# First attention of a two-layer transformer kernel: loops written out, key stores moved up, the short last key slice moved ahead

## What was changed

The loops over batches are written out on ScalarE, VectorE and TensorE. On the sync queue the stores of key heads 0 and 1 are issued ahead of the first two pieces of feed-forward weights. The last key slice (65 keys) of head 3 is computed before the third slice; for the second token tile the softmax weights are turned with the group of 65 keys first, and both value products begin with it, with a wait for each group in place of one for all. TensorE does the first slice of scores between the 65-key products of heads 0 and 1, and VectorE takes two pieces of feed-forward weights before the low half of the second of them.

```diff
--- before.py
+++ after.py
@@ -510,12 +510,13 @@
         TB, PB = 4, 6
         NG = -(-KT0 // 4)
 
-        t_order = [("ln", q) for q in range(QT)] + [("p", q, g) for q in range(QT) for g in range(NG)]
+        LAST_FIRST = [NG - 1] + list(range(NG - 1))
+        t_order = [("ln", q) for q in range(QT)] + [("p", 0, g) for g in range(NG)] + [("p", 1, g) for g in LAST_FIRST]
         tj = {name: n for n, name in enumerate(t_order)}
         TJ = len(tj)
         p_order = [("k", 0, 0), ("k", 1, 0), ("k", 0, 1), ("k", 1, 1), ("q", 0), ("q", 1), ("k", 0, 2), ("k", 1, 2)]
         p_order += [("q", 2), ("q", 3), ("c", 0), ("k", 0, 3), ("k", 1, 3)]
-        p_order += [("k", h, j) for h in (2, 3) for j in range(4)] + [("pv", 0), ("pv", 1)]
+        p_order += [("k", 2, j) for j in range(4)] + [("k", 3, j) for j in (0, 1, 3, 2)] + [("pv", 0), ("pv", 1)]
         p_order += [("v", kt) for kt in range(KT0)]
         pj = {name: n for n, name in enumerate(p_order)}
         PJ = len(pj)
@@ -619,10 +620,10 @@
                     sp.wait_ge(M["nat_lo"], (b + 1) * KT0)
                     for j in range(3):
                         load_context(sp, M, ctx4, b + 1, j)
+                key_store(b, 0)
+                key_store(b, 1)
                 ffn_weights(b, 0)
                 ffn_weights(b, 1)
-                key_store(b, 0)
-                key_store(b, 1)
                 ffn_weights(b, 2)
                 key_store(b, 2)
                 ffn_weights(b, 3)
@@ -789,9 +790,8 @@
                 exps(b, 1, (0, 1))
                 keys_hi(b, 3, (1,))
                 exps(b, 1, (2, 3))
-                keys_hi(b, 3, (2, 3))
-                for g in range(NG):
-                    probs_hi(b, 1, (g,))
+                keys_hi(b, 3, (3, 2))
+                probs_hi(b, 1, LAST_FIRST)
                 for kt in range(KT0):
                     if kt % 4 == 0:
 
@@ -807,9 +807,8 @@
 
             act.wait_ge(M["wv_loaded"], 16)
             nc.scalar.activation(K["wv"][:, 0], M["wv_raw"][:, :, :], ACT.Copy, scale=SW).then_inc(wv_hi, 1)
-            with act.Fori(0, NB - 1) as b:
-                batch(b, True)
-            batch(NB - 1, False)
+            for b in range(NB):
+                batch(b, b < NB - 1)
 
         @block.vector
         def _(dve):
@@ -835,7 +834,7 @@
                     n = pj["k", h, j]
                     dve.wait_ge(p_hi, p_hi_at(b, "k", h, j))
                     lo(kst[:, h % 2, 1, o:o + w], pbank(n)[:, 0:w], 1.0 / SW, kst[:, h % 2, 0, o:o + w], p_free[n % 2])
-                if j == 3:
+                if j == (2 if h == 3 else 3):
 
                     dve.wait_ge(p_free[n % 2], b * (PJ // 2) + n // 2 + 2)
                     dve.sem_inc(k_staged, 1)
@@ -949,11 +948,11 @@
                 nc.vector.tensor_scalar(cc[:, :], pbank(n)[:, 0:QT], SQ / math.sqrt(D) / SX, M["c0"][:, 0:1],
                                         ALU.mult, ALU.add).then_inc(p_free[n % 2], 1)
                 keys_lo(b, 0, (3,))
-                keys_lo(b, 1, (3,))
                 if sums:
                     thresholds()
                     ffn(b, 0)
                 ffn(b, 1)
+                keys_lo(b, 1, (3,))
                 maximum(b, 0, 0)
                 maximum(b, 0, 1)
                 maximum(b, 0, 2)
@@ -968,10 +967,9 @@
                         ffn(b, 3)
                 row_sum(b, 0, chain)
                 bias(b, 1, 3, chain)
-                keys_lo(b, 3, (1, 2, 3))
+                keys_lo(b, 3, (1, 3, 2))
                 ffn(b, 4)
-                for g in range(NG):
-                    probs_lo(b, 1, (g,))
+                probs_lo(b, 1, LAST_FIRST)
                 attended(b, 0)
                 ffn(b, 5)
                 row_sum(b, 1, chain)
@@ -1013,7 +1011,7 @@
             dve.wait_ge(wv_hi, 1)
             lo(K["wv"][:, 1].rearrange("p c n -> p (c n)"), M["wv_raw"][:, :, :].rearrange("p c n -> p (c n)"), SW,
                K["wv"][:, 0].rearrange("p c n -> p (c n)"), wv_lo)
-            with dve.Fori(0, 2) as b:
+            for b in range(2):
                 batch(b, True, magnitudes)
             batch(2, True, ternary, sums=True)
             batch(NB - 1, False, ternary)
@@ -1059,7 +1057,7 @@
 
             def turn(b, q, groups):
                 for g in groups:
-                    if g == 0:
+                    if g == (LAST_FIRST if q else range(NG))[0]:
 
                         pe.wait_ge(s_free, 4 * (b * QT + q + 1) + 4)
                     out = t_take(b, "p", q, g)
@@ -1069,17 +1067,15 @@
                                                    K["id32"][:, :])
                     last.then_inc(t_ready, 1)
 
-            def weights_taken(b, q):
-                for g in (NG - 1, NG - 2):
-                    n = tj["p", q, g]
-                    pe.wait_ge(t_free[n % 2], b * (TJ // 2) + n // 2 + 2)
-
-            def attend(b, q, tiles, out):
-                for kt in tiles:
+            def attend(b, q, g, out):
+
+                n = tj["p", q, g]
+                pe.wait_ge(t_free[n % 2], b * (TJ // 2) + n // 2 + 2)
+                for kt in CUT_TILES[g]:
                     r = rows(kt)
                     last = mm3(nc, out, [pT[0:r, s, kt, :] for s in range(2)], [nat[0:r, s, kt, :] for s in range(2)],
-                               kt == 0, kt == KT0 - 1)
-                if tiles[-1] == KT0 - 1:
+                               kt == CUT_TILES[LAST_FIRST[0]][0], kt == CUT_TILES[LAST_FIRST[-1]][-1])
+                if g == LAST_FIRST[-1]:
                     last.then_inc(p_ready, 1)
 
             def query(b, i):
@@ -1122,23 +1118,23 @@
                                             tot[:, :, 0:1].rearrange("p a c -> p (a c)"), start=True, stop=True)
                 last.then_inc(p_ready, 1)
                 keys(b, 0, (3,))
+
+                pe.wait_ge(q_lo, (b + 1) * DC)
+                scores(b, 0, (0,))
                 keys(b, 1, (3,))
-
-                pe.wait_ge(q_lo, (b + 1) * DC)
-                scores(b, 0)
+                scores(b, 0, (1, 2, 3))
                 keys(b, 2)
                 for j in range(4):
                     scores(b, 1, (j,))
                     turn(b, 0, (j,))
-                keys(b, 3)
+                keys(b, 3, (0, 1, 3, 2))
                 out = p_take(b, "pv", 0)
-                weights_taken(b, 0)
-                for g in range(NG):
-                    attend(b, 0, CUT_TILES[g], out)
+                for g in LAST_FIRST:
+                    attend(b, 0, g, out)
                     turn(b, 1, (g,))
                 out = p_take(b, "pv", 1)
-                weights_taken(b, 1)
-                attend(b, 1, range(KT0), out)
+                for g in LAST_FIRST:
+                    attend(b, 1, g, out)
                 pe.wait_ge(wv_lo, 1)
                 for kt in range(KT0):
                     r = rows(kt)
@@ -1148,7 +1144,7 @@
                                    [K["wv"][:, s, i, :] for s in range(2)], i == 0, i == DC - 1)
                     last.then_inc(p_ready, 1)
 
-            with pe.Fori(0, 2) as b:
+            for b in range(2):
                 batch(b)
             batch(2, sums=True)
             batch(NB - 1)
```

## The computation

```python
x = x + _L0_xattn_ref(_layernorm(x), ctx_4096, Wq, bq, Wk, bk)   # x: (4, 256, 512), ctx: (4, 1601, 512)
x = x + _L0_ffn_ref(_layernorm(x), w_up, w_down)
x = x + _L1_xattn_ref(_layernorm(x), ctx_4096, Wq, Wk, Wv, Wo)
x = x + _L1_ffn_ref(_layernorm(x), base_W, gate_W, lora_A, lora_B)

def _L0_xattn_ref(text, features, Wq, bq, Wk, bk):
    Q = jnp.einsum('btx,dx->btd', text, Wq) + bq
    K = jnp.einsum('bpx,dx->bpd', features, Wk) + bk
    attn = jax.nn.softmax(jnp.einsum('btd,bpd->btp', Q, K) * scale, axis=-1)
    return jnp.einsum('btp,bpd->btd', attn, features)

def _L1_xattn_ref(latents, context, Wq, Wk, Wv, Wo):
    hidden_states = jnp.concatenate([context, latents], axis=1)
    k = (hidden_states @ Wk).reshape(b, kv_len, N_KV_HEADS, HEAD_DIM)
    v = (hidden_states @ Wv).reshape(b, kv_len, N_KV_HEADS, HEAD_DIM)
    ...
```

## Baseline

| what | before |
|---|---|
| median of 3 runs | 2260.49 us |
| profiled execution: time, span | 2262.27 us, 2260.2 us |
| TensorE busy over the span | 2186.0 us (97%) |
| VectorE, ScalarE, GpSimd busy | 77%, 58%, 22% |
| TensorE busy from 60 to 520 us, four stretches (110, 110, 120, 120 us) | 106.62, 105.33, 111.04, 112.67 us |
| granted clock in these four | 1.00, 1.00, 0.97, 0.99 |
| TensorE idle ahead of the first value product of each batch, until VectorE read a key product | 1.24, 1.24, 1.05, 1.05 us |
| TensorE idle ahead of the third slice of key head 2, batch 1 and batch 2 | 1.39, 6.21 us |

### Profiler output for the unedited kernel

The page is one execution under the profiler, slowest core; times in us unless marked ns, Lnnn a source line. Parts: engine busy times, 40 slices in busy tenths (PEclk is TensorE's granted clock), DMA queues, the critical chain, the costliest instruction groups (busy, mean ns, idle before and its releaser), DMA issues.

```text
span 2260.2 us, 38195 instructions
## 1 busy us (share of the span) xinstructions
PE 2186.0 (97%) x14830; PEld 1416.9 (63%) x14830; DVE 1737.8 (77%) x2685; ACT 1303.7 (58%) x1963; POOL 498.7 (22%) x865
## 2 busy tenths in 40 slices
PE   6999989998799999999999999999999999999999
PEld 3544444543466676766676767676767666767665
DVE  5555545577788888888888888788888888888986
ACT  3232323226477666666667676666666666666761
POOL 2898988720000000001000000100000010000000
PEclk8999999999999999999999999999999999999999
DMA  9787788846699998999999999999999999999991
GB/s 255 237 225 260 218 261 233 221 112 137 143 163 199 166 198 152 196 216 200 167 178 189 156 193 204 203 173 172 184 162 193 200 214 170 181 173 172 171 172 38
DMA packets 1164956, 421.28 MB, mean 186 GB/s; under 512 B 1116658, under 2 KB 1116658, under 8 KB 1164786
## 3 DMA queue, kind: packets, MB, share of 16 engines
q1 hardware_dynamic: 1151394, 381.21, 85.5%
q0 software_dynamic: 10240, 33.56, 4.4%
q10 hardware_dynamic: 3152, 4.20, 0.5%
HBM read 98.52 MB, written 45.63 MB: 64 GB/s over the span
## 4 chain that ended last, share of the span: by engine, by line
PE 68%; DMA 2%; DVE 2%; ACT 2%; issue 1%; SPq 1%; POOL 0%; ACTq 0%; DVEq 0%
PE ps L61 22%; PE ps L63 22%; PE ps L62 22%; DMA weightsT<-weights 2%; DVE row_max L1686 1%; ACT weights L1584 1%; PE ps L1939 1%; PE ps L1940 1%; ACT weights L1590 1%; SPq L1468 0%; PE ps L1963 0%; DVE row_max L1688 0%; SPq L1471 0%; DVE weightsT L1853 0%; PE ps L2034 0%
## 5 line engine op out<-in xcount | busy, mean ns | idle before, releaser
L1584 ACT ACTIVATE weights<-ps,row_max 128x1024 f32<-128x1024 f32 (+1 forms) x512 | 525.0, 1031 | 401.1 <-DVE row_max L1688 400.9
L1686 DVE TENSOR_REDUCE row_max<-ps 128x1 f32<-128x1024 f32 (+1 forms) x512 | 551.9, 1119 | 176.6 <-PE ps L63 176.4
L1667 DVE SCALAR_TENSOR_TENSOR weights<-weights,row_sum 128x1857 f16<-128x1857 f32 x256 | 550.5, 2150 | 13.9 <-ACT weights L1590 13.7
L1590 ACT ACTIVATE weights<-weights,row_sum 128x1857 f16<-128x1857 f32 x256 | 473.0, 1848 | 99.9 <-DMA weightsT<-weights 64.4
L63 PE MATMUL ps<-weightsT,values 128*128 128x256 f16 x1792 | 488.5, 273 | 0.0
L62 PE MATMUL ps<-weightsT,values 128*128 128x256 f16 x1792 | 488.5, 273 | 0.0
L61 PE MATMUL ps<-weightsT,values 128*128 128x256 f16 x1792 | 488.4, 273 | 0.0
L61 PE MATMUL ps<-big,qT 128*128 128x512 f16 (+2 forms) x1152 | 409.5, 358 | 12.9 <-ACT weights L1584 12.8
L62 PE MATMUL ps<-big,qT 128*128 128x512 f16 (+2 forms) x1152 | 408.5, 357 | 0.0
L63 PE MATMUL ps<-big,qT 128*128 128x512 f16 (+2 forms) x1152 | 407.8, 356 | 0.0
L1555 POOL COPY weights<-weights 128x63 f16<-128x63 f16 x256 | 60.3, 235 | 1484.9 <-ACT weights L1590 1484.9
(11 more groups left out here) (271 smaller groups left out, 3408.1 us busy)
## 6 DMA issues: line engine op xcount, KB each, us to landing
values<-v_scr SPq DMA_DIRECT2D x16, 832.0 KB, 5.8
k_scr<-k_stage SPq DMA_DIRECT2D x16, 801.0 KB, 7.9
big<-k_scr SPq DMA_DIRECT2D x16, 801.0 KB, 6.1
ctx_raw<-in_ctx_dram SPq DMA_DIRECT2D x12, 1024.0 KB, 12.8
v_scr<-xT SPq DMA_DIRECT2D x12, 1024.0 KB, 5.1
wp_raw<-in_L_xattn_Wq_dram POOLq DMA_DIRECT2D x32, 256.0 KB, 4.5
fp_raw<-in_L_ffn_w_up_dram SPq DMA_DIRECT2D x16, 512.0 KB, 5.6
wq_scr<-wp_spl POOLq DMA_DIRECT2D x32, 256.0 KB, 5.0
```

The lines of the kernel that those rows point to most:

```text
L1584: nc.scalar.activation(sc[:, q, o:o + w], scores_half(f), ACT.Exp, bias=mx[:, q, 2:3], scale=1.0 / (SQ * SX), accum_out=rs[:, q, f:f + 1]) ...
L1590: nc.scalar.activation(hl[:, q, 0, 0:NK], sc[:, q, :], ACT.Copy, scale=rs[:, q, 3:4]).then_inc(h_done, 1)
L1667: nc.vector.scalar_tensor_tensor(dst, src, scale, hi, ALU.mult, ALU.subtract).then_inc(done, 1)
L1686: last = nc.vector.reduce_max(mx[:, q, f:f + 1], scores_half(f), AX.X)
```

## A guess before measuring

TensorE was taken to set the pace in the first attention, some 460 of 2260 us. Savings of 9.4 + 4.6 + 3.5 + 2.1 = 19.6 us, less 2 us for VectorE stalls, gave 2243 us, range 2235 to 2253.

## On the chip

Run time stayed within half a per cent, down by 0.33%.

The changed kernel takes 2252.45 us (median of 20 runs, 2248.31 to 2260.79) against 2261.18 us before (20 runs, 2255.03 to 2274.93): 8.7 us less, ratio 0.9967 with a 95% interval of 0.9957 to 0.9977. That is faster by 0.33%, half of the 17.5 us that the forecast took off. The profiled execution took 2251.32 us, its span is 2249.5 us.

What follows compares the result with a forecast made beforehand.

Steps and rivals of the forecast that it cites:

- The main cause: First attention, key head 2: storing keys first removes TensorE waits of 6.21 and 1.39 us and 1.8 us of half clock, together 9.4 us.
- The clock: Batch 2, behind the 6.21 us idle: TensorE at clock 0.50 until about 322.7 us, 3.6 us at half speed, worth 1.8 us.
- The step that failed: Key head 3: the 65-key slice before the last 512-key slice frees a bank earlier; four waits go, 4.6 us.
- Turned groups: First attention: turning group 3 first takes away TensorE's probT waits, 3.5 us.
- weight pieces that stall VectorE: First attention: weight loads queue behind the second key store, so VectorE may stall on its third piece; 2 us taken off.
- Scores between the short products: First attention: scores put between the two 65-key products cover TensorE's cc waits, 2.1 us.
- Loops: Batch loops written out: should bring nothing by itself, as TensorE crosses from batch 0 to 1 and 1 to 2 without gap.
- The 82%: Whole kernel: chance of 0.82 given to faster by over 0.5%, against 0.15 within 0.5% and 0.03 slower.

## Review

### Why the forecast had the direction right and the size wrong

**The main cause.** The 8.7 us come from issuing the key stores first. With that one edit on the old kernel the time was 2250.45 us against 2260.2 (ratio 0.9959); with the changed kernel's stores put back behind the weight pieces it was 2264.83 us against 2260.92 (ratio 1.0017), where the full change has 0.9967. The forecast put this at 9.4 us: a 6.21 us wait of TensorE in batch 2, 1.39 us in batch 1, and 1.8 us for matmuls at half clock behind the long wait. The edit alone brought 9.8 us (interval 4.5 to 14.0). Inside the changed kernel the waits in head 2 fell from 9.73 us (the six of 0.49, 1.39, 0.49, 6.21, 0.66 and 0.49) to 2.15 us, that is by 7.6 us, the 6.21 + 1.39 us of the forecast; but that match is luck: 1.66 us of the long wait stayed, and the shorter waits that went had not been counted. The clock was over-read: it stood at 0.50 for 3.1 us behind the long wait, not 3.6, and the eight matmuls from there took 3.26 us where they take 1.74 after, so the term is 1.5 us and not 1.8.

**Where that term was off in detail.** It expected the store to land near 309 us, ahead of TensorE's request at 313. It landed at about 307.6 us, but TensorE, 5.1 us earlier at the start of the batch, had asked at 307.5 us, and ScalarE and VectorE still had their 1.4 us to do. The forecast, with an issue near 300 us, allowed the store some 9 us to land; it took 13.6 us behind three 1 MB context loads, while the DMA share stood at 1.04 from 297 to 306 us. How long it takes goes with how far ahead of it those loads were issued: 4.6 us ahead it took 15.2 us (the changed kernel with the eighth weight piece later, batch 1), 6.1 us ahead 13.6, 7.4 us ahead 11.0 (the old kernel with only the stores moved, batch 2, where no wait was left) and 10.1 us ahead 8.8 (that kernel's batch 1). Each time it landed 18 to 20 us after the loads had gone out. That is read across kernels; none moved the loads alone. The Trainium skill, page "DMA: Bandwidth & Descriptors", section "Issuing engines are not separate DMA queues", says that transfers started from the sync, scalar and GpSimd engines run on the same 16 DMA engines and interleave. By that rule a place at the front of one queue does not make a store land at once, and the trace agrees: 13.6 us, with the context loads of the sync queue and GpSimd's weights in flight.

**The step that failed.** The forecast said that computing the 65-key slice ahead of the last 512-key slice of head 3 would free the value product's bank earlier and win 4.6 us, and put the cost of the new order at nothing. The four waits of 1.05 to 1.24 us (4.58 us) did go, but four of 1.84 to 1.85 us (7.38 us) came, ahead of the long slice: 2.8 us lost where 4.6 were to be won. That is 7.4 of the 9.9 us by which the profiled pair fell short of the forecast. Batch 0 before, at the value product:

```profile
107.02 0.38 PE L61 MATMUL ps<-big,probT 128*128 128x512 f16 x1 [1.24 <-DVE k_stage L817]
```

and after, at the third slice, on ScalarE, VectorE and TensorE:

```profile
100.08 0.69 ACT L730 ACTIVATE prob<-ps,mx 128x512 f32<-128x512 f32 x1 [1.40 <-DVE mx L828]
...
100.76 0.68 ACT L730 ACTIVATE prob<-ps,mx 128x512 f32<-128x512 f32 x1
...
101.42 0.59 ACT L740 ACTIVATE k_stage<-ps 128x512 f16<-128x512 f32 x1
...
102.05 0.69 DVE L816 SCALAR_TENSOR_TENSOR k_stage<-ps,k_stage 128x512 f16<-128x512 f32 x1 [2.00 <-ACT k_stage L740]
...
102.79 0.39 PE L61 MATMUL ps<-big,wk_split 128*128 128x512 f16 x1 [1.85 <-DVE k_stage L816]
```

The ring has two banks, so a product waits until VectorE has read the one two places before it, and the product between is its only cover. The short slice takes about 0.4 us wherever it is put; moving it forward moved the uncovered place from the value product to the third slice. It is dearer there because ScalarE does two exponentials first: in batch 0 the two run from 100.08 us, the key slice's high half from 101.42, VectorE's half from 102.05, and TensorE starts at 102.79. With the old slice order put back into the changed kernel the four waits of 1.85 us vanished and 1.05 us stood again ahead of each value product; the time, 2251.03 us, is too close to 2252.45 to tell the 3 us.

**Turned groups.** The forecast took 3.5 us for waits on turned softmax weights. They went. In exchange TensorE waits 1.84 us in batch 2 and 0.20 and 0.96 us in batch 3 at the value products, 3.0 us in all; the three kernels with the old turning order (the one before, the stores alone, the loops alone) show no wait there. Ahead of the 1.84 and the 0.96 us VectorE is still at feed-forward weights. In batch 2 it had sat idle for 2.46 us until the eighth weight piece landed:

```profile
354.89 1.07 DVE L886 TENSOR_SCALAR fp_tern<-fp_raw,tot 128x1024 bf16<-128x1024 f32 x1 [2.46 <-DMA fp_raw<-in_L_ffn_w_up_dram]
...
357.20 0.68 DVE L816 SCALAR_TENSOR_TENSOR xT<-ps,xT 128x512 f16<-128x512 f32 x1
```

The forecast took off 2 us for weight pieces that stall VectorE, but on the third piece, as loads queue behind the stores; that one stalled VectorE for 1.13 us without a wait of TensorE, and it was the eighth that cost. Taking the eighth piece later removed the 1.84 us, but that kernel took 2259.77 us, with new waits on transfers: one for a store whose context loads had gone out closer ahead of it, one for a transpose, for a reason left open.

**Scores between the short products.** Forecast 2.1 us; 0.9 came. The cc waits (2.07 us) went, and the scores now start before the last query slice is written: 0.29 to 0.30 us in each batch, 1.17 us.

**Loops.** Forecast nothing; the loops alone gave 2262.84 us, ratio 1.0013 (0.9995 to 1.0031).

In the profiled pair the terms are 7.6 (head 2) + 1.5 (clock) - 2.8 (head 3) + 0.5 (turned groups) + 0.9 (scores) = 7.7 us, where the forecast had 17.6, of the 9.7 us by which the first attention shrank; 1.4 us of the rest is the clock at its start, and 0.6 us is not accounted for. The stretch at the start is not put down to the change: it lasted 2.9 us after and 3.1 us with the loops alone, 5.7 us before, and 5.3 to 5.6 us in the four other kernels, three of which have the loops written out too.

**The range.** The forecast of 2243 us came with 2235 to 2253 us; the median of 2252.45 us lies just inside. The 82% for more than 0.5% was too sure: it treated four separate removals of waits as if no wait would surface at the next place in a two-bank ring.

### What to carry to other kernels

Before crediting the removal of a wait in a two-place ring, go through the next few products and ask, for each, which product is its cover; a short one in the order leaves a hole wherever it stands, and only its place can be chosen. On a queue that is worked through in program order, issue first what another engine's buffer waits for, and reckon the landing from the transfers in flight, not from the issue. When one wait goes, look at which transfers it had covered: in three kernels here TensorE then waited for a context transpose, though that the one follows from the other is not shown.

### What was not expected of the hardware

The idle of TensorE for one late store differs much: 6.21 us before, 6.38 us with the loops written out, 16.33 us with the stores put back into the changed kernel, there for a store issued at 309.53 us that ScalarE saw landed only at 324.65 us. That last one stands in a single long execution (2272.53 us), and why the store took 15.1 us there is open. Behind that idle the granted clock was 0.50 to about 331 us, 5 us after the matmuls resumed at 326.11 us; behind 6.21 us it was 0.50 for 3.1 us. Behind 2.76 us (loops alone) the first matmuls still ran at full clock, and the 0.50 came 0.9 us later. The Trainium skill, page "TensorE: Matmul & The Clock Gate", section "What's actually happening", says that the half rate is the default state and activity releases it; the trace agrees for the two long waits: 1.00 before them, 0.50 (1.2 GHz) once TensorE had stood still, and 1.00 again while it worked.

In three of the five other kernels that were run TensorE waited for a context transpose near the start of a batch: 3.07 us with the stores alone, 4.69 and 1.10 us with the old slice order, 2.15 us with the weight piece later. Neither the kernel before nor the changed one shows such a wait in its profile. Each of these kernels had shorter waits elsewhere than the kernel before; whether that is the reason, or the landing only varies, is open.
